# Head norms moved beside the relation tables, run gaps moved into the edge pipeline's block

### Which function is being tuned?

```python
# relational graph attention (edges are sorted by target)
h_all = jnp.einsum('nf,rof->rno', x, W).reshape(r, n, h, d)      # "relation tables", 8 relations
h_src = h_all[edge_type, src]; h_dst = h_all[edge_type, dst]
scores = einsum(h_src, attn_src) + einsum(h_dst, attn_dst)       # then leaky relu, slope 0.2
amax = jnp.maximum(segment_max(scores, dst), 0.0)
w = jnp.exp(scores - amax[dst]);  w = w / (segment_sum(w, dst)[dst] + 1e-12)
out = segment_sum(h_src * w[..., None], dst)
# linear attention
k = _layer_norm(k, ln_k_g, ln_k_b)                               # per head of 64
v = _layer_norm(v, ln_v_g, ln_v_b)
kv = jnp.einsum('bhsd,bhse->bhde', k, v) / S
out = einsum(q, kv) @ wo.T + bo
```

### What was edited?

The diff makes three edits. (1) The mixer's keys and values are computed ahead of the tables, and its weights are loaded together with the relation weights. (2) The head norms become a class whose VectorE work runs inside the tables' block; ScalarE copies all five banks there, and takes the norms' square root after eight tiles. (3) The run gaps' loads, comparisons and exchange run at the head of `attend`'s block, where GpSimd's gathers wait for none of it; the descent test comes behind the gaps instead of before them.

```diff
-def head_norms(g, name, kv, gain, shift):
+class HeadNorms:
...
+    def vector(self, v):        # the body of the VectorE block of head_norms, unchanged
...
+    def scalar(self, act):
+        act.wait_ge(self.var, 1)
+        self.nc.scalar.activation(self.t[:, 0, :], self.t[:, 1, :], ACT.Sqrt).then_inc(self.root, 1)
...
-def relation_tables(g, name, c, xn, wt, table, dst_rows):
+def relation_tables(g, name, c, xn, wt, table, dst_rows, norms):
...
                 def drain(t, b):
                     act.wait_ge(stored[b], (t - b) * 16 + 32)
-                    for n in range(half):
-                        act.wait_ge(summed, (t + 2) * (nb + 1) + n + 1)
+                    for n in range(nb):
+                        act.wait_ge(summed, (t + 2) * banks + n + 1)
                         nc.scalar.copy(out[:, b, 2 * n:2 * n + 2, 0:D],
-                                       po[:, n, :].rearrange("p (r d) -> p r d", d=D)).then_inc(read_a, 1)
+                                       po[:, n, :].rearrange("p (r d) -> p r d", d=D)).then_inc(read, 1)
+                    act.wait_ge(summed, (t + 3) * banks)
+                    nc.scalar.copy(out[:, b, :, D:RW], po[:, nb, 0:sc].rearrange("p (r h) -> p r h", h=HD))
+                    nc.scalar.copy(near[:, b, :].rearrange("p (h r) -> p r h", h=HD),
+                                   po[:, nb, sc:2 * sc].rearrange("p (r h) -> p r h", h=HD)).then_inc(read, 1)
...
                 turn_copy(0, 0)
+                with act.Fori(0, NT // 6) as i:
+                    pair(i)
+                norms.scalar(act)
+                with act.Fori(NT // 6, NT // 2) as i:
+                    pair(i)
...
             @block.vector
             def _(v):
-                v.sem_inc(read_v, nb + 1 - half)
                 nc.vector.memset(beyond, 0.0).then_inc(none, 1)
-
-                def drain(t, b):
...
-                tiles(v, NT, drain)
+                norms.vector(v)
...
# attend
+        with ExitStack() as early:
+            gaps = RunGaps(g, ctx, early, c, targets, gaps_dram, pseq)
...
+                gaps.loads(sp, 0)
+                gaps.sequence(sp)
                 part_loads(0)
+                gaps.exchange(sp)
                 part_loads(1)
                 part_loads(2)
...
+                gaps.loads(act, 1)
+                act.wait_ge(gaps.read_s, 32)
                 for p in range(-1, NPART):
...
+                gaps.turn_flag(pe)
                 own_scores(0, *range(MG))
...
+                gaps.find(v)
                 targets_of_lanes(0, 0)
                 targets_of_lanes(0, 1)
                 own_scores(0)
                 scores(0)
...
# build_program, second layer
-            fold_attention(g, "fold", wrel, wt, attn)
-            relation_tables(g, "tab", c, c.xn, wt, table, dst_rows)
-        g.end_of_stage()
...
                 kv = g.sb(mix, "kv", [P, NT, 2 * D])
                 turn(g, "kv1", c, c.xn, project=(wkv, 2 * D, None, kv))
-                head_norms(g, "kvn", kv, gain, shift)
+                g.end_of_stage()
+                with ExitStack() as own:
+                    norms = HeadNorms(g, own, "kvn", kv, gain, shift)
+                    relation_tables(g, "tab", c, c.xn, wt, table, dst_rows, norms)
                 fold_context(g, "fold1", c, kv, wq, wo, fold)
...
-        with ExitStack() as own:
-            gaps = RunGaps(g, own)
-            run_gaps(g, c, gaps, targets, gaps_dram)
-            g.end_of_stage()
-            attend(g, "att", c, gaps, table, dst_rows, targets, sums)
+        attend(g, "att", c, table, dst_rows, targets, sums, gaps_dram)
```

More of the change, by code:

```diff
@@ L1494, in _ @@
                 nc.scalar.activation(q, q, ACT.Exp).then_inc(exped, 1)
-def head_norms(g, name, kv, gain, shift):
[L1499 to L1504, removed]
-        kvh = kv.rearrange("p t (h d) -> p (t h) d", d=64)
[L1506 to L1542, removed]
@@ new lines, with __init__, wide, over_tiles @@
+class HeadNorms:
+    def __init__(self, g, ctx, name, kv, gain, shift):
+        self.nc, self.kv, self.gain, self.shift = g.nc, kv, gain, shift
+        self.nh = 2 * D // 64
+        self.st = g.sb(ctx, f"{name}_st", [P, NT * self.nh, 6])
+        self.t = g.sb(ctx, f"{name}_t", [P, 4, NT * self.nh])
+        self.link_s, self.per_head, self.var, self.root = (
+            g.sem(f"{name}_{s}") for s in ("chain", "stats", "var", "root"))
+    def vector(self, v):
+        nc, nh, st, t, kv = self.nc, self.nh, self.st, self.t, self.kv
+        kvh = kv.rearrange("p t (h d) -> p (t h) d", d=64)
+        with v.Fori(0, NT) as i:
+            for j in range(nh):
+                ins = nc.vector.bn_stats(
+                    st[:, ds(i * nh + j, 1), :].rearrange("p a s -> p (a s)"),
+                    kvh[:, ds(i * nh + j, 1), :].rearrange("p a d -> p (a d)"))
+            ins.then_inc(self.per_head, 1)
+        v.wait_ge(self.per_head, NT)
+        link = chain(v, self.link_s, 0)
+        s = [st[:, :, k] for k in range(6)]
+        link(nc.vector.tensor_tensor(t[:, 0, :], s[1], s[4], ALU.add))
+        link(nc.vector.tensor_scalar(t[:, 3, :], t[:, 0, :], 0.5, None, ALU.mult))
+        link(nc.vector.tensor_tensor(t[:, 0, :], s[1], s[4], ALU.subtract))
+        link(nc.vector.scalar_tensor_tensor(out=t[:, 1, :], in0=t[:, 0, :], scalar=16.0,
+                                            in1=t[:, 0, :], op0=ALU.mult, op1=ALU.mult))
+        link(nc.vector.tensor_tensor(t[:, 2, :], s[2], s[5], ALU.add))
+        link(nc.vector.tensor_tensor(t[:, 2, :], t[:, 2, :], t[:, 1, :], ALU.add))
+        nc.vector.tensor_scalar(t[:, 1, :], t[:, 2, :], 1.0 / 64, EPS, ALU.mult, ALU.add).then_inc(self.var, 1)
+        v.wait_ge(self.root, 1)
+        link(nc.vector.reciprocal(t[:, 1, :], t[:, 0, :]))
+        def wide(x):
+            return x.rearrange("p (h o) -> p h o", o=1).to_broadcast([P, NT * nh, 64])
+        def over_tiles(x):
+            return x.rearrange("p (o h) -> p o h", o=1).to_broadcast([P, NT, 2 * D])
+        link(nc.vector.tensor_tensor(kvh, kvh, wide(t[:, 3, :]), ALU.subtract))
+        link(nc.vector.tensor_tensor(kvh, kvh, wide(t[:, 1, :]), ALU.mult))
+        link(nc.vector.tensor_tensor(kv, kv, over_tiles(self.gain), ALU.mult))
+        link(nc.vector.tensor_tensor(kv, kv, over_tiles(self.shift), ALU.add))
+    def scalar(self, act):
+        act.wait_ge(self.var, 1)
+        self.nc.scalar.activation(self.t[:, 0, :], self.t[:, 1, :], ACT.Sqrt).then_inc(self.root, 1)
@@ L1632, in relation_tables @@
         po = g.ps(ctx, f"{name}_po", [P, nb + 1, MMN])
-        staged, turned, copied, summed, read_a, read_v, none, none_out = (
-            g.sem(f"{name}_{s}") for s in ("staged", "turned", "copied", "summed", "read_a", "read_v",
-                                           "beyond", "beyond_out"))
+        staged, turned, copied, summed, read, none, none_out = (
+            g.sem(f"{name}_{s}") for s in ("staged", "turned", "copied", "summed", "read", "beyond", "beyond_out"))
         stored = [g.sem(f"{name}_stored{b}") for b in range(2)]
-        half = nb // 2
+        banks = nb + 1
         with nc.Block() as block:
@@ L1648, in _ @@
                 pe.sem_inc(turned, 2)
-                pe.sem_inc(summed, 2 * (nb + 1))
+                pe.sem_inc(summed, 2 * banks)
                 def flip(t, b):
@@ L1660, in multiply @@
                     pe.wait_ge(copied, t + 3)
[L1661 to L1666, removed]
+                    for n in range(banks):
+                        pe.wait_ge(read, t * banks + n + 1)
                         w = MMN if n < nb else 2 * sc
@@ L1682, in _ @@
                 act.sem_inc(copied, 2)
-                act.sem_inc(read_a, half)
+                act.sem_inc(read, banks)
                 def turn_copy(t, b):
                     act.wait_ge(turned, t + 3)
-                    act.wait_ge(summed, (t + 1) * (nb + 1))
+                    act.wait_ge(summed, (t + 1) * banks)
                     nc.scalar.copy(stT[:, b, :, :], pt[:, b, 0:D].rearrange("p (k n) -> p k n", k=KT)
@@ L1728, in step @@
                 def step(t, b):
-                    sp.wait_ge(read_v, (t + 2) * (nb + 1 - half))
+                    sp.wait_ge(read, (t + 2) * banks)
                     sp.dma_start(table[ds(t * P, P), :, :], out[:, b, :, :]).then_inc(stored[b], 16)
@@ L1822, in __init__ @@
         self.back = g.sb(ctx, "run_gap_back", [1, NPART, PRUNS + 1])
[L1825 to L1839, removed]
-            g.sem(f"gap_{s}") for s in ("sequence_in", "chain", "least", "kept", "read", "descents", "turned"))
[L1841 to L1857, removed]
-                sp.dma_start(seq[:, row - 1:row + 1], targets[2:2 + NC * P].rearrange("(q n) -> q n", q=P)[:, row - 2:row]
-                             ).then_inc(seq_in, 16)
-                loads(sp, 0)
-                sp.wait_ge(least_s, 2)
-                with nc.allow_non_contiguous_dma(reason="few numbers"):
-                    for k in range(2):
```

(152 more changed lines are left out.)

20 lines of the change are left out of this document (6 added, 14 removed).

### Where does the old version spend its time?

One profiled execution on the slowest core, in us unless ns is written; L12 is line 12 of the kernel. 1 busy time (PEld: TensorE's weight loads), 2 busy tenths in 40 slices (PEclk: granted clock), 3 DMA queues, 4 the chain that ended last, 5 costly groups with the idle time before them and its releaser, 6 DMA issues. The chain is left out here.

```text
span 4742.8 us, 52284 instructions
## 1 busy us (share of the span) xinstructions
PE 3298.2 (70%) x14322; PEld 2412.2 (51%) x14323; DVE 2080.1 (44%) x4400; ACT 620.1 (13%) x1234; POOL 1075.0 (23%) x1246
## 2 busy tenths in 40 slices
PE   1899799679846317999549603267777777737998
PEld 0666588568725215777424303144555554525555
DVE  6999601310143630000132284366666666742333
ACT  0111100110022102232102100000000000002222
POOL 2300100000010231000310001666666666400000
PEclk9999899889978658999769856577777776757999
DMA  3522244234300012112223102344444444200000
GB/s 102 218 95 95 100 125 125 69 116 133 97 10 0 0 55 77 49 53 82 62 90 145 62 0 43 102 113 120 119 123 120 120 120 119 71 31 20 14 13 27
DMA packets 311385, 383.64 MB, mean 81 GB/s; under 512 B 42672, under 2 KB 255489, under 8 KB 307841
## 3 DMA queue, kind: packets, MB, share of 16 engines
q1 hardware_dynamic: 240642, 221.16, 14.3%
q0 software_dynamic: 49040, 140.22, 10.3%
q10 hardware_dynamic: 21616, 21.21, 1.5%
HBM read 270.97 MB, written 111.53 MB: 81 GB/s over the span
## 5 line engine op out<-in xcount | busy, mean ns | idle before, releaser
L1972 POOL DMA_INDIRECT att_ring<-relation_rows,table_row x784 | 780.0, 995 | 441.1 <-issue 221.8
L2083 PE MATMUL att_acc<-att_ring,att_onehot 128*128 128x264 f32 x1568 | 529.5, 466 | 214.0 <-issue 196.6
L2083 PEld LDWEIGHTS att_acc<-att_ring,att_onehot 128*128 128x128 f32 x1568 | 340.4, 227 | 353.4 <-issue 302.4
L446 PE MATMUL counts_acc<-onehot_lo,onehot_key 128*128 128x400 bf16 x2000 | 361.7, 336 | 44.6 <-DVE onehot_key L428 44.6
L425 DVE TENSOR_SCALAR onehot_lo<-node_ids,source_lo 128x800 bf16<-128x800 int16 x1000 | 350.9, 419 | 0.0
L446 PEld LDWEIGHTS counts_acc<-onehot_lo,onehot_key 128*128 128x128 bf16 x2000 | 267.8, 139 | 142.6 <-DVE onehot_key L428 84.3
L625 PE MATMUL agg_agg<-x_gnn,agg_slab 128*128 128x257 f32 x1250 | 278.6, 382 | 66.1 <-DMA agg_slab<-edge_counts 66.1
L2046 PE MATMUL att_po<-att_near,att_onehotT 128*128 128x64 f32 x1568 | 229.9, 305 | 94.8 <-DVE att_onehotT L2143 51.8
L625 PE MATMUL agg_agg<-xn,agg_slab 128*128 128x257 f32 x1250 | 277.5, 381 | 22.3 <-DMA agg_slab<-edge_counts 22.3
L625 PEld LDWEIGHTS agg_agg<-x_gnn,agg_slab 128*128 128x128 f32 x1250 | 238.6, 191 | 102.3 <-DMA agg_slab<-edge_counts 66.5
L2046 PEld LDWEIGHTS att_po<-att_near,att_onehotT 128*128 128x128 f32 x1568 | 216.5, 219 | 103.9 <-issue 103.0
(11 more groups left out here) (391 smaller groups left out, 4355.0 us busy)
## 6 DMA issues: line engine op xcount, KB each, us to landing
agg_slab<-edge_counts SPq DMA_DIRECT2D x50, 1600.0 KB, 7.4
edge_counts<-counts_out SPq DMA_DIRECT2D x100, 400.0 KB, 2.4
relation_rows<-tab_out SPq DMA_DIRECT2D x25, 1056.0 KB, 4.0
att_targets<-targets SPq DMA_DIRECT2D x28, 896.0 KB
wide_w<-L_ffn_W ACTq DMA_DIRECT2D x14, 1024.0 KB, 6.9
att_ring<-relation_rows,table_row POOLq DMA_INDIRECT x784
expert_rows_in<-blank_rows POOLq DMA_DIRECT2D x34, 256.0 KB
expert_rows_out<-blank_rows POOLq DMA_DIRECT2D x33, 256.0 KB
```

Of the source, the lines that this page charges most:

```text
L446: mm = nc.tensor.matmul(acc[:, k, h, 0:HALF_LO], oh_key[:, k, :, j], oh_lo[:, k, j, h * HALF_LO:(h + 1) * HALF_LO], start=False, stop=Fals ...
L1972: nc.gpsimd.indirect_dma_start(slots(p)[:, j, :], None, rows_of, bass.IndirectOffsetOnAxis(ap=c.row[:, n:n + 1], axis=0)).then_inc(landed[ ...
L2083: mm = nc.tensor.matmul(acc[:, 0:RW], oh[:, j, :], slots(p)[:, j, :], start=j == 0, stop=False)
```

### How fast was the old version?

| | us |
|---|---|
| median of 3 runs | 4776.59 (4770.77 to 4787.19) |
| profiled execution, time | 4744.46 |
| profiled execution, span | 4742.8 |
| busy in the span: PE / PEld / DVE / ACT / POOL | 3298.2 / 2412.2 / 2080.1 / 620.1 / 1075.0 |
| granted TensorE clock, mean | 0.818 |

### Faster or slower?

The edit saved 2.9% of the run time.

The changed kernel took 4640.18 us (median of 4 runs, 4635.05 to 4650.32) against 4774.26 us (4770.77 to 4787.19) for the kernel before on the same chip: a ratio of 0.9714, 95% interval 0.969 to 0.9738, so 134 us less. Both halves of the change pay, but each less than was forecast: of 178 us expected, 44 did not come.

What follows compares the result with a forecast made beforehand. The prediction took the path as a chain of stages with one busy engine each, TensorE setting the pace in the tables. 119 + 5 + 12 + 42 = 178 us off 4776.6 gave 4599; it predicted 4602 us, range 4565 to 4650.

Steps and rivals of the forecast that it cites:

- Step one: Tables: ScalarE copies all banks without slowing TensorE, VectorE does the head norms beside them; about 119 us leave the path.
- worst case: Wide norms block GpSimd's staging copies, stalling TensorE most of 119 us; gathers delay gap loads, costing 60 us or more: 4795 us.
- Step two: Fold behind the tables: 13.83 us on a clock just out of idleness, some 5 us less behind busy tables.
- Step three: Load between tables and keys, inside 27.68 us of idle time, joins an earlier load; half given back, 12 us counted.
- Step four: Pipeline opening: gathers start at once, their flood ends 55 us sooner; 42 us counted, as run gaps precede the first scores.
- price of 4690 us: Opening: only the gap loads are held back until the gather flood's end, costing 60 us or more; about 4690 us.

Runs made afterwards that it cites:

- the changed kernel's second trace: The changed kernel without edit, measured again on one chip with the kernel before: 4633.55 us against 4783.08 us, ratio 0.9694.

### Why was the prediction right in its range and too high in its gain?

The forecast was 4602 us, between 4565 and 4650, from 178 us saved; 4640 us was measured, 134 us saved. The direction and the main mechanism were right. All four terms of its sum came out too large: 119 us became 104, 5 became nothing, 12 became 8 and 42 became 20. The largest misses are the last term, the work that the gathers delay, and a wait of GpSimd's copies that the sum left out.

**The main cause of the gain is the idle time of TensorE during the head norms.** Before, TensorE stood still for 119.75 us while VectorE did statistics and four wide operations; after, it stands for 5.13 us there. With only the mixer's half of the change (norms beside the tables, joined load) the kernel took 4638.55 us against 4747.05, 108.5 us less; with only the run gaps' half, 4720.29 us, 27 us less. The sum is 135 us; the whole change gave 134 us, and 149.5 us when both kernels were measured once more.

**Step one: norms beside the tables save about 119 us.** The idle time did go, but for 5 us. But the prediction took it that the tables keep their pace when VectorE is otherwise busy, since TensorE was the busy engine there and ScalarE can copy all banks. ScalarE could: TensorE was busy for 91 of 91 us while the statistics ran. (The prediction's figure of 157 busy us in 185 came from a window that ran past the end of the tables; over the tables alone TensorE was busy for 191.6 of 191.7 us, so any wait there lengthens them.) What broke the pace was GpSimd's copy that stages each tile: 0.40 us alone, 13.65 us beside a VectorE operation of 13.57 us with two inputs in SBUF. TensorE waited 5.50 and 4.20 us for it, and the twenty products of the two tiles behind these waits took 8.92 and 8.95 us instead of 7.48, at a granted clock of 0.87 in that stretch instead of 1.00. The tables took 202.6 us instead of 191.9. With the four operations cut into pieces of about 2.8 us no copy took over 2.82 us, and the tables took 189.1 us: 13.5 us came back. The Trainium skill, page "SBUF — State Buffer", section "Who interferes with whom", says that a VectorE instruction with two SBUF inputs contends with a GpSimd instruction that reads SBUF, and the page's summary, "rules for kernel authors", that the second one to issue is blocked until the first finishes. The trace agrees: 13.57 us of the one are 13.65 us of the other. The prediction had this mechanism only in its worst case, priced at most of 119 us, and gave it no term in its sum; beside four such operations, with a tile every 7.5 us, its price was 13.5 us.

**Step two: the fold gets 5 us cheaper on a warm clock.** It took 14.42 us instead of 13.83. The granted clock over the fold, a mean over TensorE's two levels of 1.2 and 2.4 GHz, was 0.79 of the upper one, where it had been 1.00 and 0.98 during the tables, and 0.83 in the fold before: an idle time of 5.13 us ahead of the fold went with a lowered clock as one of 119.75 us had. The term is nil, and it was too large from the start: with 0.83 granted before, full clock could have saved some 2.4 us of 13.83 (an estimate from these two numbers).

**Step three: taking the load between tables and keys into an earlier one saves 12 us.** It saves about 8. The idle time ahead of the keys fell from 27.68 to 1.94 us, but the load that the mixer's weights joined grew from 14.9 to 32.3 us. The bytes of the weights are not to blame: with seventeen short rows (a bias, gains and shifts, each spread over 128 partitions) loaded apart, the joined load took 19.4 us with the mixer's four large weights still in it, and the rows alone 19 us at 30 GB/s, with 2320 of the 2449 packets under 512 bytes. The prediction read the old idle time as one lump and did not ask which transfers it was made of. The Trainium skill, page "DMA: Bandwidth & Descriptors", section "Bandwidth", says that transfers under 64 KB are dominated by their descriptors, and gives 32% of the peak rate at 64 KB, for loads that GpSimd issues. The trace agrees in kind for loads that SyncE and ScalarE issue: sixteen of the rows are transfers of 32 KB, and their rate of 30 GB/s stands against 330 GB/s and more once the relation weights are under way.

**Step four: with the run gaps inside the pipeline's block the gathers start 55 us sooner, and 42 of these stay.** They start 54 us sooner, but only some 20 us reach the first shares (the first softmax weights of the pipeline), and 27 us were measured at the end for this half alone. This is the largest miss. The prediction saw that the gathers delay the opening, and concluded that the opening ends when the flood of gathers ends. It doesn't: it ends when the work that the flood held up is done. In the changed kernel VectorE gets through the run gaps in 49 us in the middle of the flood, and then waits 67.3 us for a product that TensorE's records show as done 52 us earlier; it goes on 7 us after the last gathered row, and the 18 us of scans are still ahead. The kernel before had lost time in the same way, but in two waits of 21.46 and 25.63 us ahead of and behind its last scans, and its first shares came just as its 84 gathers ended. When the gathers of parts 1 and 2 were held until the first part was through, that wait was 11.07 us and the first shares' input came 79.7 us after the first gather instead of 137.3; the stall then appeared with the held gathers (24.37 and 15.38 us on VectorE, 20.68 and 12.85 us on TensorE), and the kernel's ratio stayed 0.9714. So moving the gathers moved the stall: long runs of back-to-back gathers hold up the handoff between TensorE and VectorE. By what means is open: instructions that arrive late would fit TensorE's waits without a named cause, but the instruction queues have no packet between 2851.7 and 2951.4 us, around the stall's end, and no run here tells late instructions from a late signal.

In sum, by stages of the two traces of the kernel before and after, up to the first shares: 130.0 us saved between the two folds (with the longer tables already in it), 17.4 given back in the load, 1 saved around the mixer's output; then 54 saved ahead of the gathers and 34 lost behind them. That is 134 us. That it equals the measured gain is partly luck: behind the first shares the two traces differ by 22 us more, to the changed kernel's disadvantage (1113 against 1091 us from the first shares to the last), and the trace of the kernel before is at the level of a chip on which it takes 4747 us, not 4774.

Two of the prediction's own figures don't add up. It names 4602 us where its sum is 4599. And its price of 4690 us for gap loads that the gathers hold back doesn't follow from its terms: 4599 without the 42 us saved and with 60 us lost is 4701. That case did not occur: 22 us passed from the first issue of the gap loads to their first use before, and 25 us after.

### What carries over to other kernels?

Work moved onto an idle engine is not free if its long instructions hold up a short one of its neighbour, as 13.57 us of VectorE held up a copy of 0.40 us: look for the small GpSimd or VectorE operation that feeds the pace-setting engine, compare its period with the longest single instruction that you put beside it, and cut that instruction to less than the slack. A load's idle time should be split into its transfers before it is moved; seventeen short rows (0.66 MB) cost 19 us here, more than the 14.9 us of the relation weights' 4 MB. And when a block's opening lies under a flood of gathers, starting the flood sooner moves its end, but here the work that has to hand over between engines in its middle waited, so that only 20 of 54 us arrived.

### What did the runs show of the hardware?

- A GpSimd copy of 128x256 waits for the whole of a VectorE operation with two SBUF inputs: 0.40 us alone, 13.65 us beside one of 13.57 us, at most 2.82 us beside pieces of about 2.8 us; it gets in between two operations of a row.
- An indirect gather's issue was held up beside VectorE as well: in the changed kernel's second trace one took 4.91 us instead of 0.95, from 2810.58 us until the end of the run gaps' first comparison and scaling (4.01 and 2.04 us from 2809.29 us on):

```profile
2810.58 4.91 POOL L1955 DMA_INDIRECT att_ring<-relation_rows,table_row  x1 [0.30 <-issue]
...
2809.29 4.01 DVE L1868 TENSOR_TENSOR run_far<-gap_targets 112x7196 bf16<-112x7196 int16 x1 [22.57 <-issue]
2813.33 2.04 DVE L1869 TENSOR_SCALAR run_far<-run_far 112x7196 bf16<-112x7196 bf16 x1
```

- 84 gathers back to back (110 us) went with a wait of 67 to 68 us of VectorE for a product that TensorE had finished, in each of the four kernels that had the run gaps inside the pipeline's block and did not hold the gathers.
- The same program differs by chip: the kernel before took 4739.86 to 4748.67 us on one (seven runs) and 4771.69 to 4794.44 us on another (seven runs).
